# adaLN attention with a mixture of experts: first loads regrouped over two DMA queues, silu step moved within VectorE's order

## The edit

ScalarE's queue loads only c, 4 columns, with a semaphore of its own. The 384 columns of the first modulation weights are loaded from SyncE's queue, behind both halves of x and ahead of `late`. On VectorE, the silu product moves from ahead of the second half's statistics to between these and their means.

```diff
+        c_in = sem("c_in")
@@ sync
             sp.dma_start(x_sb[:, 0, 0:HT], x0[:, 0:HT]).then_inc(x0_half_in, 16)
             sp.dma_start(x_sb[:, 0, HT:T], x0[:, HT:T]).then_inc(x_in[0], 16)
+            sp.dma_start(early_sb[:, B:B + 3 * D], early[:, B:B + 3 * D]).then_inc(early_in, 16)
             sp.dma_start(late_sb[:], late).then_inc(late_in, 16)
@@ scalar
-            act.dma_start(early_sb[:, 0:B + 3 * D], early[:, 0:B + 3 * D]).then_inc(early_in, 16)
-            act.wait_ge(early_in, 16)
+            act.dma_start(early_sb[:, 0:B], early[:, 0:B]).then_inc(c_in, 16)
+            act.wait_ge(c_in, 16)
             act.activation(silu_t[:], c_t, ACT.Tanh, scale=0.5).then_inc(silu_tanh_ready, 1)
@@ vector
-            def stats1_half(h):
-
-                t0 = h * HT
-                dve.wait_ge((x0_half_in, x_in[0])[h], 16)
-                layer_stats(0, 0, x_sb, stats1_ready, t0, t0 + HT)
-                layer_mean_var(0, 0, stats1_ready, mean_var1_ready, var_eps1_ready, t0, t0 + HT)
-
@@ vector
-            stats1_half(0)
+            dve.wait_ge(x0_half_in, 16)
+            layer_stats(0, 0, x_sb, stats1_ready, 0, HT)
+            layer_mean_var(0, 0, stats1_ready, mean_var1_ready, var_eps1_ready, 0, HT)
+            dve.wait_ge(x_in[0], 16)
+            layer_stats(0, 0, x_sb, stats1_ready, HT, T)
 
             dve.wait_ge(silu_tanh_ready, 1)
             dve.scalar_tensor_tensor(silu_twice[:], silu_t[:], 1.0, c_t, ALU.add, ALU.mult).then_inc(silu_ready, 1)
-            stats1_half(1)
+            layer_mean_var(0, 0, stats1_ready, mean_var1_ready, var_eps1_ready, HT, T)
             norm1(0, 0, HT)
             norm1(0, HT, T)
```

## The computation

```python
mod = (silu(c) @ wmod).reshape(4, 6, 1, 128)
sa, ca, ga, sb, cb, gb = (mod[:, i] for i in range(6))
ga, gb = (sign(g) * maximum(abs(g), 0.25) for g in (ga, gb))     # sign(0) = 1
h = layernorm(x) * (1 + ca) + sa
x = x + ga * attention(h, Wq, Wk, Wv)                            # one head, softmax over 512
h = layernorm(x) * (1 + cb) + sb
x = x + gb * moe(h)     # 1 shared and 8 routed experts of hidden size 256, top 2, exact gelu
```

## The kernel as it stood

| | |
|---|---|
| Time, median of 3 runs | 170.41 us (170.29 to 170.67) |
| Profiled execution | 170.46 us, its span 168.5 us |
| Granted TensorE clock | 0.997 of full |
| TensorE matmuls busy | 163.0 us (97%) |
| VectorE busy | 141.4 us (84%) |
| ScalarE busy | 132.7 us (79%) |
| Chain that ended last | PE 77%, DVE 12%, issue 3%, ACT, POOL and DMA 2% each |

### Its profile

One profiled execution on the slowest core, in us unless ns is written; L12 is line 12 of the kernel. 1 busy time (PEld: TensorE's weight loads), 2 busy tenths in 40 slices (PEclk: granted clock), 3 DMA queues, 4 the chain that ended last, 5 costly groups with the idle time before them and its releaser, 6 DMA issues.

```text
span 168.5 us, 3024 instructions
## 1 busy us (share of the span) xinstructions
PE 163.0 (97%) x834; PEld 131.7 (78%) x834; DVE 141.4 (84%) x394; ACT 132.7 (79%) x247; POOL 48.1 (29%) x59
## 2 busy tenths in 40 slices
PE   7899999999999999999999999999999999999992
PEld 5756588989999878888888876888888888888860
DVE  1869875967997999997799999899999898989842
ACT  3337877899699889998598689889878889888842
POOL 3344246856998030000491000192000000000000
PEclk9999999999999999999999999999999999999998
DMA  6990000000000690000590010086010067010001
GB/s 161 361 425 12 4 0 0 2 4 0 0 0 6 188 305 11 0 0 10 192 288 20 4 58 0 11 256 239 2 64 0 10 250 245 0 64 4 0 0 62
DMA packets 7040, 13.72 MB, mean 81 GB/s; under 512 B 952, under 2 KB 1872, under 8 KB 6768
## 3 DMA queue, kind: packets, MB, share of 16 engines
q1 hardware_dynamic: 6880, 13.34, 22.9%
q10 hardware_dynamic: 144, 0.20, 0.6%
HBM read 12.42 MB, written 1.11 MB: 80 GB/s over the span
## 4 chain that ended last, share of the span: by engine, by line
PE 77%; DVE 12%; issue 3%; ACT 2%; POOL 2%; DMA 2%; DVEq 0%; ACTq 0%
PE bank L971 20%; PE bank L973 20%; PE bank L972 20%; PE bank L1065 4%; PE bank L1027 3%; PE bank L1039 2%; DVE stats L621 2%; DVE nmax L675 2%; DMA x_sb<-x 2%; DVE x_sb L688 1%; PE bank L1004 1%; PE bank L988 1%; DVE t_lo L915 1%; PE bank L1051 1%; DVE bank L732 1%
## 5 line engine op out<-in xcount | busy, mean ns | idle before, releaser
L575 ACT ACTIVATE p_sb<-bank,late_sb 128x512 f32<-128x512 f32 x72 | 49.3, 684 | 6.3 <-PE bank L973 5.5
L587 ACT ACTIVATE t_hi<-pt_sb 128x512 fp32r<-128x512 f32 x64 | 40.3, 630 | 6.8 <-DVE pt_sb L907 6.1
L915 DVE TENSOR_TENSOR t_lo<-pt_sb,t_hi 128x512 fp32r<-128x512 f32 x64 | 43.8, 684 | 1.5 <-ACT t_hi L587 1.3
L971 PE MATMUL bank<-t_hi,w_hi 128*128 128x512 f32 x72 | 29.4, 409 | 0.2 <-DVE t_lo L915 0.2
L971 PE MATMUL bank<-h_hi,w_hi 128*128 128x512 f32 x72 | 28.9, 402 | 0.0
L973 PE MATMUL bank<-h_hi,w_lo 128*128 128x512 f32 x72 | 28.5, 396 | 0.0
L972 PE MATMUL bank<-t_lo,w_hi 128*128 128x512 f32 x72 | 28.5, 396 | 0.0
L973 PE MATMUL bank<-t_hi,w_lo 128*128 128x512 f32 x72 | 28.5, 396 | 0.0
L972 PE MATMUL bank<-h_lo,w_hi 128*128 128x512 f32 x72 | 28.5, 396 | 0.0
L406 POOL TENSOR_TENSOR ex<-euler,le 128x32 f32<-128x32 f32 x2 | 12.8, 6420 | 39.7 <-DVE le L721 39.7
L907 DVE TENSOR_TENSOR pt_sb<-p_sb,wb_even 128x512 f32<-128x512 f32 x32 | 21.9, 684 | 1.7 <-ACT p_sb L575 1.7
(11 more groups left out here) (132 smaller groups left out, 247.7 us busy)
## 6 DMA issues: line engine op xcount, KB each, us to landing
wb_even<-wt_dram SPq DMA_DIRECT2D x16, 256.0 KB, 5.3
w_sb<-wt_dram SPq DMA_DIRECT2D x16, 256.0 KB, 5.0
w_sb<-w SPq DMA_DIRECT2D x2, 1152.0 KB, 8.0
x_sb<-x SPq DMA_DIRECT2D x3, 256.0 KB, 4.5
out<-x_sb SPq DMA_DIRECT2D x3, 256.0 KB, 2.0
x_sb<-x SPq DMA_DIRECT2D x2, 128.0 KB, 3.0
out<-x_sb SPq DMA_DIRECT2D x2, 128.0 KB, 1.8
late_sb<-late SPq DMA_DIRECT2D x1, 205.5 KB, 3.1
```

What stands on the lines that cost most here:

```text
L575: act.activation(act_sb[:, K % SL], hid_ps[K % AHEAD][:], ACT.Gelu, bias=b1[:, k // HC, k % HC:k % HC + 1]).then_inc(gelu_ready, 1)
L587: act.activation(t_hi[:, K % SL], src[:, K % SL], ACT.Copy).then_inc(t_hi_ready, 1)
L915: dve.tensor_tensor(t_lo[:, K % SL], src[:, K % SL], full(t_hi[:, K % SL]), ALU.subtract).then_inc(t_lo_ready, 1)
L971: pe.matmul(ps, lhs[0], rhs[0], start=start, stop=False)
```

## Timing with the edit

Change in run time: -0.4%.

| | before | after |
|---|---|---|
| Median of 22 runs each | 170.38 us | 169.83 us |
| Lowest to highest | 169.77 to 170.77 | 168.43 to 171.50 |
| Profiled execution / its span | 170.46 / 168.5 us | 168.91 / 167.1 us |
| TensorE matmuls busy | 163.0 us | 160.8 us |
| VectorE busy | 141.4 us | 141.6 us |

The medians differ by 0.55 us, 0.3%. The ratio of after to before is 0.996, with a 95% interval of 0.9943 to 0.9977. The runs also scatter three times as widely as before.

What follows compares the result with a forecast made beforehand. It took the start to be bound by x's first half, through VectorE's statistics and silu, to TensorE's first modulation matmuls. Terms 0.5 - 0.42 gave 0.1 us, up to 0.4; taking 0.2 it predicted 170.2 us, range 169.7 to 170.6.

Steps and rivals of the forecast that it cites:

- The likeliest outcome named: Whole kernel: a time within 0.2% of before, chance 0.50, against faster 0.37 and slower 0.13.
- the sum: Start of the first modulation matmuls: 0.5 - 0.42, a gain of 0.1 us, or up to 0.4; 0.2 us taken.
- the range: Whole kernel: 169.7 to 170.6 us, around a predicted 170.2 us.
- x lands about 0.5 us sooner: First half of x: without 197 KB of weights sharing the DMA engines it arrives an estimated 0.5 us sooner.
- The silu product, put behind the second statistics, loses 0.42 us of that: VectorE: silu would start 1.30 us after the first pair of statistics instead of 0.88, 0.42 us lost.
- The weights land near 4.2, ahead of silu: SyncE's queue: weights issued at 1.65 behind both halves of x, 461 KB through near 4.2, still ahead of silu.
- TensorE is busy from its first modulation matmuls on, so the sooner normalisation of x is worth nothing: Second half's means and normalisation: they come 0.4 us earlier, but TensorE is busy until then, so no gain was counted.

## Looking back

### Why the prediction was wrong

The likeliest outcome named was no change beyond 0.2%, and the sum gave 0.1 us: x landing 0.5 us sooner, less 0.42 us for the silu step. The kernel became faster by 0.55 us in the median (ratio 0.996, interval 0.9943 to 0.9977). The time, 169.83 us, lay in the range, but not by way of this sum: in the profile after the change the first modulation matmuls start 0.41 us later than before (5.32 against 4.91), and the run is faster all the same. What failed is that all gain was looked for at the start of these matmuls: the silu step was charged in full although it had left the path, and the sooner normalisation of x was put at nothing.

**The main cause is the order of the loads: the first modulation weights no longer travel beside the first sequence of x but behind it, x lands 0.6 us sooner, and the kernel takes 169.83 us instead of 170.38.** With the new loads but the old place of the silu step the kernel took 169.77 us (ratio 0.9957), all of the gain. With only the silu step moved it took 170.68 us against 170.30. With the new loads but the weights moved ahead of x on SyncE's queue the gain was gone (170.36 us against 170.19, ratio 1.0009), though c still came alone on ScalarE's queue. With the weights one place further back, behind the later weights, no gain was measured either (170.48 us against 170.19, ratio 0.9996), but the interval, 0.9965 to 1.0027, does not exclude one.

Step by step:

1. *x lands about 0.5 us sooner.* Right: in the profiled runs its first statistics start at 3.12 instead of 3.73, and in the other profiles with x ahead of the weights at 2.89 to 3.03. The page "DMA: Bandwidth & Descriptors" of the Trainium skill, section "Queues, rings and completion order", says that a DMA engine takes turns between the queues it has work for. The trace agrees: from two queues, x and the weights landed within 0.3 us of each other before the change (3.71 and 3.94).
2. *The silu product, put behind the second statistics, loses 0.42 us of that.* The delay has the right size, but it was charged to a path that it had left, and it took away most of the forecast gain. With the old loads and only the silu step moved the first modulation matmuls did start 0.46 us later (5.37 against 4.91). With the new loads the product ends at 4.54, but nothing waits for it then: the weights land at 5.28 in this profile, and at 4.47 where the silu step was put back, when silu had ended at 3.94. Undoing the move bought nothing measurable (169.77 against 169.83 us).
3. *The weights land near 4.2, ahead of silu.* Wrong in three of four profiles. The estimate took the bytes up to and with them, 461 KB, at the old rate; but in the profile after the change some 860 KB had moved by 5.28, loads issued behind them among these. From the same place in the queue the landing varied: 4.47, 4.71 and 5.28 in three profiles, and near 4.2, ahead of silu, in the one of the kernel after with two more matmuls on zeros at the start. In the three the first matmuls' release passed from the silu product, and so from x, to the weights.
4. *TensorE is busy from its first modulation matmuls on, so the sooner normalisation of x is worth nothing.* This is the term that was put at nothing and should not have been. It holds at the slow pace, which the single profile before the change showed (1.41 us for the first six modulation matmuls, 2.03 for the first q projection). In other runs TensorE is at the full pace by about 5 us (0.83 and 1.10 us after the change), and then it can catch up with the normalisation and wait for it (for 0.2 us ahead of the second transposes in two profiles). One of these had the old loads: in a run of 169.21 us, with one more matmul on zeros at the start, the chain of waits went from x through the statistics and GpSimd's reciprocal root to the tiles and the transposes. There, x landing sooner is on the path.

What supports the fourth point: both kernels run matmuls on zeros from 0.99 us on, before their first operands have landed. With these removed, so that the first modulation matmuls are TensorE's first work, the old loads gave 170.64 us and the new ones 170.38; against the kernel before on the same chip that is 1.0012 and 1.0007, nearly the same. Both profiles took 2.79 us from the first modulation matmuls to the q projection, at the slow pace. The intervals (0.9993 to 1.0031, 0.9985 to 1.0030) do not rule out a small gain.

The slow pace and the full pace differ nearly twofold for equal matmuls, although the granted clock reads 1.00 in both. On the page "TensorE: Matmul & The Clock Gate" the Trainium skill gives the two levels as 1.2 and 2.4 GHz and says that the moment of the rise varies between runs of one kernel ("What's actually happening"), and it warns that the recorded clock events have been seen to be unreliable ("Seeing it yourself"). The traces agree with the warning, as the durations differ under one reading. Between kernels the moment of the rise did vary: with the new loads and the silu step put back the six modulation matmuls at 4.51 already took 0.83 us, while with the old loads the first q projection at 7.70 still took 2.03; within one kernel, of which there is one profile each, no run here shows it. The pause of TensorE ahead of its first modulation matmuls does not decide the gain: filling it left the medians near what they were (170.26 us with the old loads, 169.54 us with the new ones), and a longer pause with the old loads gained nothing (170.68 us).

**What stays open.** How a sooner x becomes 0.55 us in the median is argued, not shown. In the ten profiles the pace divides the times: the four runs whose first six modulation matmuls took 0.83 to 1.00 us lie at 168.91 to 169.21 us, the six with 1.28 to 1.42 us at 169.72 to 170.75 us, and the lowest and the highest of these six both have the new loads. Among the four, the runs with x ahead of the weights are only 0.2 to 0.3 us ahead of the one with the old loads (168.91, 168.97 and 168.99 against 169.21 us), less than the 0.55 us of the medians. Of 46 runs with x first and the weights right behind it (the change, the change with the silu step put back, and the change with the pause filled) 19 lie at or below 169.50 us; of 103 runs of the kernel before, 4. So it seems that more runs reach the full pace early with the new loads; but the pace of a run without a profile is not known, the one profile with the old loads may understate the difference, and why the order of the loads should move the moment of the rise no run shows.

Part of what the sooner x could give is also given back. In the run with the silu step put back TensorE was ahead by 0.8 us at its first modulation matmuls (4.51 against 5.32), yet the second row maximum of the attention on VectorE came at 11.37, as after the change (11.36): VectorE had to wait until 6.88 for the second sequence of x, which the change issues 0.5 us later.

### What to carry to other kernels

When a load moves in a queue, sum again which operand of the next step lands last: here the release passed from the silu product to the weights in three of four profiles, and a step that looked costly fell off the path. Estimate a landing from loads in the same place of a trace, with their spread, rather than from the bytes ahead of it. Before calling the start of a kernel bound by TensorE, compare the durations of equal matmuls early and late in the trace: a start that is bound by TensorE at the slow pace can be bound by the loads at the full one.

### What the runs showed of the hardware that was not expected

The load of c, 2 KB, took 2.5 us from issue to landing after the change, longer than the 2.3 us of each half of x (128 KB), issued with it and 0.4 us later. And the order of a few loads changed the scatter of the whole kernel: 169.77 to 170.77 us before, 169.95 to 170.85 with the weights ahead of x, 168.43 to 171.50 with them behind x, and 168.66 to 172.65 with them one place further back.
